# One order by expert in place of three epochs, in units of four blocks, with six of eight row transfers on ScalarE

## The chip, the core and the metric

The kernel runs on one core of one Trainium2 chip. The core has TensorE (PE, matmul), VectorE (DVE), ScalarE (ACT), GpSimd (POOL) and SyncE (SP), each with its own instruction stream, and 16 DMA engines that all of SP's, ScalarE's and GpSimd's transfers share. The metric is the device time of one execution in microseconds; the shown time before is the median of three runs.

## The reference, cut to what matters

Two perceiver layers on 2048 tokens of width 256 (32 batches of 64). Everything up to the last block is the same before and after. The last block is a mixture of experts:

```python
logits = x @ router_w.T + expert_bias[None, :]          # 160 experts
probs = jax.nn.sigmoid(logits)
top_w, top_idx = jax.lax.top_k(probs, 8)
top_w = 2.5 * top_w / (jnp.sum(top_w, axis=-1, keepdims=True) + 1e-09)
combine = zeros.at[arange(T)[:, None], top_idx].set(top_w)
h1 = jax.nn.silu(jnp.einsum('th,eih->eti', x, w_gate))  # 128 wide
routed = jnp.einsum('eti,ehi->th', h1 * combine.T[:, :, None], w_down)
out = x_in + routed + jax.nn.silu(x @ w_gate_shared.T) @ w_down_shared.T
```

So 16384 pairs of a token and an expert are to be computed, and each token's eight results are weighted and summed. The experts' shares are uneven: some experts get over a thousand tokens, 49 get none.

## The kernel before

**Up to the expert stage.** phase1 and phase2 work through 16 tiles of 128 tokens, in an order that due times written into the code set (weave). While the router runs, GpSimd scatters each token's normalized row eight times into xs_d, a buffer in HBM of 416 pages of 64 rows (L727); a page belongs to one expert and is given out when the expert needs it, and column 256 of a row holds the number of its pair. count_pages finds each page's expert. order_pages sorts the pages by a key of expert and page number and writes two tables of words on one partition: table[0], which weight block each place loads (L790, L791), and table[1], which page each place reads (L795).

**Places, slots and turns.** There are 416 places: 13 turns over 32 slots. A slot is 128 x 512 words of SBUF that hold one expert's gate and down weights (256 KB). Consecutive pages in the sorted order go to one slot in consecutive turns, so that a slot that stays with its expert need not load again: table[0] then holds a number over 1000 and the transfer is skipped whole (bounds_check). Before, the pages are sorted within three epochs, those given out by tiles 0 to 7 first (nine turns), then those of tiles 8 to 11 and of tiles 12 to 15 (two turns each); count_pages adds 256 to the key of pages that come after an epoch (the marks called jump), and an expert has pages in several epochs.

**The expert loop.** It goes by doubles (two blocks of two pages, 104 of them; slots m % 8 * 4 and on). For each: turn transposes the gathered rows (L983) and VectorE copies them (L987); up is the gate product with two matmuls side by side in the array's halves (L998), then Silu on ScalarE (L1003); flip transposes (L1010) and VectorE copies (L1014); down is the second product (L1023), VectorE copies it to y (L1029), and GpSimd scatters it by pair number into y_d in HBM (two a double, L1033). Step m of the loop issues down(m-4), flip(m-3), up(m-1) and turn(m); banks alternate, so each engine waits for the one two doubles back. weigh gathers the routing weights on VectorE between them (L1043).

**Who issues what.** For two doubles SP issues, in this order: three row transfers (68 KB each, L953, after a load of three words into registers, L950), then a load of eight words (L894) and eight weight transfers (L897), the latter when the slots' last down is done (D.wait). ScalarE issues the other five row transfers, those of double m + 6 at the head of step m:

```python
for m in range(DOUBLES + DOWN):
    if m + AHEAD < DOUBLES:
        rows_act(m + AHEAD)
```

**The sum.** A tile's eight rows of y_d are read into SBUF (1 MB), weighted and added to X, and the tile is stored. Since all rows of tiles 0 to 7 are done after the first epoch, these eight are read inside the loop (read_early, at set steps) and added there by VectorE, three instructions a step (add_early, L1094). Tiles 8 to 11 are read when their doubles are done, tiles 12 to 15 behind the last scatter (L1155 to L1159). Of the last eight tiles VectorE adds five (L1180) and TensorE three, by matmuls with diagonal matrices that ScalarE made (spread, L1060).

Of the kernel before, what the change touches and what calls it, by code (L numbers as in the profile page):

```python
# [8 lines left out]
I32 = mybir.dt.int32  # L9
U32 = mybir.dt.uint32  # L10
# [17 lines left out]
DEEP = SLOTS // 4  # L28
AT_ONCE = 2
# [5 lines left out]
EARLY = 2  # L35
EPOCH_KEYS = 256
EPOCHS = ((8, 9), (4, 2), (4, 2))
# [186 lines left out]
def phase2(nc, a, turns, keys_values, routes, rings, sem, bank, X, XN, ident, small, dchain, pool_waits, resident, kT, vv, qs, qb, bg2, sc):  # L224
# [5 lines left out]
    with ph:  # L230
# [52 lines left out]
        jump = sb("jump", [P, EXPERTS])  # L283
# [20 lines left out]
        link(dve.memset(jump[:, :], 1.0))  # L304
        dve.memset(jump[:, EXPERTS - 1:EXPERTS], float(EPOCH_KEYS + 1 - EXPERTS)).then_inc(s_set, 1)
# [13 lines left out]
        for e in (pe, dve, pool):  # L319
            e.wait_ge(s_set, 12)  # L320
# [411 lines left out]
        def count_pages(j):  # L732
            yield 273.00
            few, many = P * TOPK * j // PAGE, (P * TOPK * (j + 1) + EXPERTS * (PAGE - 1)) // PAGE
            ends_epoch = [sum(tiles for tiles, _ in EPOCHS[:n + 1]) - 1 for n in range(len(EPOCHS))]
            mark = ones_e if j == TILES - 1 else jump if j in ends_epoch else owner
            unsure = [c for c in range(CHUNKS) if P * (c + 1) > few and (P * c < many or j in ends_epoch)]
            for n, c in enumerate(unsure):
                last = dve.scalar_tensor_tensor(out=(late[:, :], spot[:, 0, :])[n % 2], in0=ends[j % 2][:, 1:], scalar=page[:, c:c + 1],
                                                in1=mark[:, :], op0=ALU.is_le, op1=ALU.mult, accum_out=counts[:, c, j:j + 1])  # L740
                if n % 2 and c < unsure[-1]:
                    link(last)
            R.done(j, "dve", last, "counted")
            R.wait(dve, "counted", j)

        def order_pages():
# [35 lines left out]
            grid = lambda v, at, turns: v[:, at * SLOTS:(at + turns) * SLOTS].rearrange("o (s t) -> o s t", s=SLOTS)  # L782
            by_turn = lambda v, at, turns: v[:, at * SLOTS:(at + turns) * SLOTS].rearrange("o (t s) -> o s t", s=SLOTS)
            dve.wait_ge(s_pages, 2)
            link(dve.tensor_copy(key, bank[7][0:1, 0:PAGES]))
            link(dve.tensor_scalar(owners, key, PAGE_BITS, EPOCH_KEYS - 1, ALU.logical_shift_right, ALU.bitwise_and))
            link(dve.tensor_tensor(same[:, 1:], owners[:, 1:], owners[:, 0:PAGES - 1], ALU.is_equal))
            at = 0
            for _, turns in EPOCHS:
                dve.tensor_copy(by_turn(table[0], at, turns)[:, :, 0:1], grid(owners, at, turns)[:, :, 0:1])  # L790
                dve.scalar_tensor_tensor(out=by_turn(table[0], at, turns)[:, :, 1:], in0=grid(same, at, turns)[:, :, 1:], scalar=1000.0,  # L791
                                         in1=grid(owners, at, turns)[:, :, 1:], op0=ALU.mult, op1=ALU.add)
                for half in range(2):
                    first, some = half * BLOCKS + at * SLOTS // 2, turns * SLOTS // 2
                    last = dve.tensor_scalar(table[1][:, first:first + some].rearrange("o (t d) -> o d t", t=turns),  # L795
                                             key[:, at * SLOTS:(at + turns) * SLOTS].rearrange("o (d h t) -> o d h t", h=2, t=turns)[:, :, half, :],
                                             (1 << PAGE_BITS) - 1, None, ALU.bitwise_and)
                at += turns
# [5 lines left out]
            load_weights(nc, a, table, range(EARLY), w, s_w)  # L804
# [86 lines left out]
def load_weights(nc, a, table, doubles, w, s_w):  # L891

    sp, first = nc.sync, 4 * doubles[0]
    _, which = nc.values_load_multi_w_load_instructions(table[0][0:1, first:first + 4 * len(doubles)], engines=[mybir.EngineType.SP])  # L894
    for m in doubles:
        for k in range(4):
            sp.dma_start(w[m % DEEP * 4 + k], a["wexp"][bass.ds(which[4 * m + k - first], 1)].rearrange("a p n -> (a p) n"),  # L897
                         bounds_check="skip_entire_dma").then_inc(s_w[m % DEEP], 16)


def experts(nc, a, sem, bank, ident, table, xs_d, y_d, X, XN, tops, rates, spots, wts, spare, rings, dchain, out):


    flat = lambda v: v.rearrange("p m n -> p (m n)")
    pe, dve, act, pool, sp = nc.tensor, nc.vector, nc.scalar, nc.gpsimd, nc.sync
    UP, FLIP, DOWN, AHEAD, WEIGHED = 1, 3, 4, 6, 9
    FETCHED, RESULTS, HELD = 16, 6, 4
    ex, pT, xw, slot_id, w, xgT, (hidden, h), s_rows, s_table, s_w = rings
    ph = ExitStack()
    with ph:  # L910
# [13 lines left out]
        whole, partial, half_k = (8, 9, 11, 12, 14), (10, 13, TILES - 1), TOPK // 2  # L924
        diagonals = [(t, k) for t in partial for k in range(half_k if t == TILES - 1 else TOPK)]
        room = flat(xw[1][:, :, :]), flat(xw[0][:, :, :])[:, 512 * 3:]
        diag = [buf[:, n * P:(n + 1) * P] for buf in room for n in range(buf.shape[1] // P)]
        by_rows = lambda v: v.rearrange("p (k n) -> p k n", k=TOPK)
        early = [XN[:, 0:8, :], XN[:, 8:16, :], by_rows(flat(spots[:, :, :])[:, 0:TOPK * DIM])]
        final = [by_rows(flat(pT[:, 4 * z:4 * z + 4, :])) for z in range(2)]  # L930
        final += [by_rows(xg[:, 4 * z:4 * z + 4, :, :].rearrange("p d g n -> p (d g n)")[:, 0:TOPK * DIM]) for z in range(4)]
        g = [early[t % 3] for t in range(10)] + final
        s_early, s_final, s_added = [sem(f"s_early_rows{z}") for z in range(3)], [sem(f"s_final_rows{z}") for z in range(2)], sem("s_added")

        held = {}

        def load(m):
            for n in range(m, m + AT_ONCE):
                D.wait(sp, "pe", n - DEEP)
            load_weights(nc, a, table, range(m, m + AT_ONCE), w, s_w)  # L940

        def room_for(queue, m):
            gone = m - FETCHED
            if gone >= 0:
                T.wait(queue, "pe", gone)
                queue.wait_ge(s_y[gone % RESULTS], (gone // RESULTS + 1) * 32)

        def numbers(engine, half, block, n):
            first = half * BLOCKS + block
            return nc.values_load_multi_w_load_instructions(table[1][0:1, first:first + n], engines=[engine])[1]  # L950

        def fetch(queue, m, g, half, page):
            queue.dma_start(xg[half * PAGE:(half + 1) * PAGE, m % FETCHED, g, :], pages[bass.ds(page, 1)].rearrange("a p n -> (a p) n"),  # L953
                            bounds_check="skip_entire_dma").then_inc(s_g[m % FETCHED], 16)

        def rows_sp(m):
            upper = numbers(mybir.EngineType.SP, 0, 2 * m, 3)
            room_for(sp, m)
            for g in range(2):
                fetch(sp, m, g, 0, upper[g])  # L960
            room_for(sp, m + 1)
            fetch(sp, m + 1, 0, 0, upper[2])

        def rows_act(m):
            if m % 2 == 0:
                held["lower"] = numbers(mybir.EngineType.Activation, 1, 2 * m, 4)
                room_for(act, m)
                for g in range(2):
                    fetch(act, m, g, 1, held["lower"][g])
            else:  # L970
                upper = numbers(mybir.EngineType.Activation, 0, 2 * m + 1, 1)
                room_for(act, m)
                for g in range(2):
                    fetch(act, m, g, 1, held["lower"][2 + g])
                fetch(act, m, 1, 0, upper[0])

        def turn(m):
            bk = bank[m % 2]
            pe.wait_ge(s_g[m % FETCHED], (m // FETCHED + 1) * 64)
            T.wait(pe, "dve", m - 2)  # L980
            for c in range(2):
                for g in range(2):
                    last = pe.transpose(bk[:, (2 * c + g) * P:(2 * c + g + 1) * P], xg[:, m % FETCHED, g, c * P:(c + 1) * P], ident[:, :])  # L983
            T.done("pe", last)
            T.wait(dve, "pe", m)
            U.wait(dve, "pe", m - HELD)
            T.done("dve", dve.tensor_copy(xgT[m % HELD], bk[:, :]))  # L987

        def up(m):
            bk = bank[2 + m % 2]  # L990
            pe.wait_ge(s_w[m % DEEP], (m // DEEP + 1) * 64)
            T.wait(pe, "dve", m)
            U.wait(pe, "act", m - 2)
            for g in range(2):
                for c in range(2):
                    for half in range(2):
                        at = (2 * c + g) * P + half * PAGE
                        last = pe.matmul(bk[half * PAGE:(half + 1) * PAGE, g * P:(g + 1) * P], xgT[m % HELD][:, at:at + PAGE],  # L998
                                         w[m % DEEP * 4 + 2 * g + half][:, c * P:(c + 1) * P], start=(c == 0), stop=(c == 1))
# [905 lines left out]
```

## Time and profile before

| what | value |
|---|---|
| median of three runs | 1464.85 us (1459.95 to 1466.56) |
| the profiled execution, its own time | 1461.56 us |
| its span, first to last instruction | 1460.1 us |
| mean granted TensorE clock | 0.957 of full speed |
| PE / DVE / ACT / POOL busy | 89% / 68% / 39% / 38% |
| bytes moved by DMA | 198.04 MB |

Busy shares are means over stages that are limited by different things; the expert stage runs from about 1041 us to the end, and what is said of it is read from windows of that stage. PE busy is modelled, since matmuls overlap. An instruction of a queue (SPq, ACTq) is the issue of a transfer, not its flight. A DMA share over 1 means that all 16 engines had work all the time.

### The profile page before, as it was taken

What the parts mean: (1) busy time and instruction counts of PE and PEld (TensorE: products, weight loads), DVE (VectorE), ACT (ScalarE), POOL (GpSimd) and SP (SyncE); (2) the same over time, 40 slices, a digit from 0 to 9 for tenths busy, and PEclk for the clock granted to TensorE, in tenths of its full rate; (3) what the DMA queues carried; (4) which work ended last, traced back from release to release, by engine and by line L of the source; (5) the groups of instructions that cost most, each with busy time, mean ns of one, the idle gap of its engine ahead of it and who ended that gap; (6) DMA issues with size and microseconds to landing.
All of it is one profiled execution on the core that took longest, in us unless ns stands there. A gap on an engine that the chain in (4) does not pass through costs nothing. (4 is left out here: it accounts for less than half of the span.)

```text
span 1460.1 us, 34391 instructions
## 1 busy us (share of the span) xinstructions
PE 1297.7 (89%) x11447; PEld 879.7 (60%) x11447; DVE 992.3 (68%) x2798; ACT 574.2 (39%) x1696; POOL 547.8 (38%) x721
## 2 busy tenths in 40 slices
PE   7999999999998689898999898987578989988894
PEld 4666666666665466666666666665355656655563
DVE  3766566566665458888878888876456666764796
ACT  3544455455444365666655665643001111111110
POOL 1010110111010114565655565655235555655463
PEclk9999999999999799999999999997799999999997
DMA  8432313232410001111112111113699999989875
GB/s 255 153 109 80 115 66 107 88 115 73 136 51 1 30 16 56 50 57 53 58 62 68 50 61 50 44 51 109 188 305 314 315 305 293 300 275 285 249 235 196
DMA packets 132798, 198.04 MB, mean 136 GB/s; under 512 B 24165, under 2 KB 91396, under 8 KB 130704
## 3 DMA queue, kind: packets, MB, share of 16 engines
q1 hardware_dynamic: 66672, 110.22, 24.7%
q10 hardware_dynamic: 49824, 50.96, 11.4%
q0 software_dynamic: 16128, 34.67, 7.0%
q8 instruction: 94, 1.54, 0.5%
q14 instruction: 80, 0.66, 0.1%
HBM read 184.59 MB, written 78.25 MB: 180 GB/s over the span
## 5 line engine op out<-in xcount | busy, mean ns | idle before, releaser
L1033 POOL DMA_INDIRECT y_d<-y,xg x208 | 208.2, 1001 | 196.2 <-DVE y L1029 163.1
L1003 ACT ACTIVATE ex<-bank 128x256 f32<-128x256 f32 x104 | 40.0, 384 | 344.3 <-PE bank L998 255.9
L987 DVE COPY ex<-bank 128x512 f32<-128x512 f32 x104 | 71.9, 691 | 122.8 <-PE bank L983 117.4
L727 POOL DMA_INDIRECT xs_d<-xw,slot_id x128 | 132.9, 1039 | 36.6 <-issue 31.2
L426 ACT ACTIVATE ex<-bank,nmC 128x256 f32<-128x256 f32 x256 | 119.8, 491 | 8.6 <-DVE nmC L420 8.1
L439 PE MATMUL bank<-ident,ex 128*128 128x128 f32 x512 | 81.3, 283 | 26.9 <-DVE pTC L445 12.8
L439 PEld LDWEIGHTS bank<-ident,ex 128*128 128x128 f32 x512 | 57.4, 142 | 73.8 <-issue 31.3
L420 DVE TENSOR_REDUCE nmC<-bank 128x2 f32<-128x512 f32 x128 | 81.9, 684 | 8.0 <-PE bank L411 7.9
L983 PE MATMUL bank<-ident,xg 128*128 128x128 f32 x416 | 72.9, 301 | 11.9 <-DMA xg<-xs_d 11.6
L1029 DVE COPY y<-bank 128x512 f32<-128x512 f32 x104 | 71.6, 688 | 11.1 <-PE bank L1023 7.5
L1666 POOL COPY recxB<-recB 128x128 f32<-128x128 f32 x32 | 8.4, 292 | 175.5 <-DVE recB L1661 175.5
L1327 POOL TENSOR_TENSOR stB<-stB,small 128x1 f32<-128x1 f32 x32 | 20.2, 632 | 140.9 <-DVE stB L1324 140.9
L1464 ACT ACTIVATE sm<-sm,nm 128x256 f32<-128x256 f32 x128 | 63.5, 500 | 15.8 <-DVE nm L1456 15.8
L1356 PE MATMUL bank<-cT,wk0a 128*128 128x512 f32 x128 | 62.0, 608 | 7.0 <-DMA wk0b<-in_wk0b 7.0
L983 PEld LDWEIGHTS bank<-ident,xg 128*128 128x128 f32 x416 | 46.7, 148 | 31.7 <-issue 17.8
L1380 PE MATMUL bank<-wv0a,cT 128*128 128x512 f32 x128 | 60.3, 593 | 0.1
L411 PE MATMUL bank<-kTC,qxC 32*128 32x256 f32 x512 | 50.0, 426 | 10.2 <-ACT ex L426 9.8
L426 ACT ACTIVATION_READ_ACCUMULATOR ex<-bank,nmC 128x1 f32 x256 | 56.8, 222 | 0.0
L219 ACT COPY vvC<-bank 128x512 f32<-128x512 f32 x32 | 17.2, 589 | 92.4 <-PE bank L214 92.4
L445 ACT COPY pTC<-bank 128x512 f32<-128x512 f32 x80 | 48.0, 639 | 9.3 <-PE bank L439 9.3
L1456 DVE CUSTOM_DVE_ANT_0 sm<-bank,mb 128x256 f32<-128x256 f32 x128 | 49.2, 422 | 3.3
L1327 POOL TENSOR_TENSOR stA<-stA,small 128x1 f32<-128x1 f32 x16 | 8.8, 549 | 109.6 <-DVE stA L1324 109.6
(382 smaller groups left out, 3375.0 us busy)
## 6 DMA issues: line engine op xcount, KB each, us to landing
xs_d<-zeros ACTq DMA_DIRECT2D x16, 1768.0 KB, 7.1
pTC<-in_wexp SPq DMA_DIRECT2D x104, 256.0 KB
xg<-xs_d ACTq DMA_DIRECT2D x260, 68.0 KB
cT<-in_ctx SPq DMA_DIRECT2D x32, 512.0 KB, 3.8
wh<-in_wexp SPq DMA_DIRECT2D x52, 256.0 KB
cT<-in_wexp SPq DMA_DIRECT2D x52, 256.0 KB
kTC<-in_wexp SPq DMA_DIRECT2D x52, 256.0 KB
vvC<-in_wexp SPq DMA_DIRECT2D x52, 256.0 KB
```

Source lines behind the costliest of these rows:

```text
L411: last = pe.matmul(bank[hp][:, 256 * b:256 * b + 256], qx[z][rows, m, b, :, :].rearrange("p h t -> p (h t)"), kT[z][rows, m, 256 * b:256 * ...
L420: D.done(i, "dve", dve.tensor_reduce(nm[:, u, :], bank[hp][:, :].rearrange("p (b n) -> p b n", b=2), AX.X, ALU.max, negate=True), f"m{u}")
L426: last = act.activation(ex[:, u, 256 * b:256 * b + 256], bank[hp][:, 256 * b:256 * b + 256], ACT.Exp, bias=nm[:, u, b:b + 1], accum_out=su ...
L439: last = pe.transpose(bk[:, q * P:(q + 1) * P], ex[:, u, q * P:(q + 1) * P], ident[:, :])
L727: pool.indirect_dma_start(out=xs_d, out_offset=bass.IndirectOffsetOnAxis(ap=slot_id[z][:, k:k + 1], axis=0), in_=xw[z][:, k, :], in_offset ...
L983: last = pe.transpose(bk[:, (2 * c + g) * P:(2 * c + g + 1) * P], xg[:, m % FETCHED, g, c * P:(c + 1) * P], ident[:, :])
L987: T.done("dve", dve.tensor_copy(xgT[m % HELD], bk[:, :]))
L1029: D.done("dve", dve.tensor_copy(y[:, n, :, :].rearrange("p g n -> p (g n)"), bk[:, :]))
L1033: pool.indirect_dma_start(out=y_d, out_offset=bass.IndirectOffsetOnAxis(ap=who, axis=0), in_=y[:, n, g, :], in_offset=None, bounds_check=l ...
L1356: pe.matmul(bank[m][:, :], wka[:, m * P:(m + 1) * P], cT[z][:, 0, :], start=True, stop=False)
L1380: pe.matmul(bank[q][:, :], cT[z][:, 0, q * P:(q + 1) * P], wva[:, :], start=True, stop=False)
L1464: last = act.activation(sm[:, j, n, :], sm[:, j, n, :], ACT.Exp, bias=nm[:, h:h + 1], scale=-1.0, accum_out=sums[:, h:h + 1])
```

## The change

The epochs go: pages are sorted once, by expert and page, and 13 turns run over one order. A step handles a unit of four blocks (two doubles); turn and down still go by doubles, up, Silu and flip by a unit. Register loads are of four words (SP, rows), eight (SP, weights) and eight (ScalarE, rows). SP issues two of a unit's eight row transfers, ScalarE six, those of unit m + 2 behind the Silu of unit m. No tile is read or added inside the loop: all 16 are read behind the last scatter, through a ring of eight places, ten added by VectorE in pairs, six by TensorE, whose 48 diagonals ScalarE makes behind the last down.

```diff
-DEEP = SLOTS // 4
-AT_ONCE = 2
+DEEP = SLOTS // 8
-EARLY = 2
-EPOCH_KEYS = 256
-EPOCHS = ((8, 9), (4, 2), (4, 2))
+UNITS = DOUBLES // 2
+AT_SP = 2
...
-            mark = ones_e if j == TILES - 1 else jump if j in ends_epoch else owner
-            unsure = [c for c in range(CHUNKS) if P * (c + 1) > few and (P * c < many or j in ends_epoch)]
+            unsure = [c for c in range(CHUNKS) if P * (c + 1) > few and P * c < many]
...
+            dve.wait_ge(s_rows[0], 16 * TOPK * TILES // 2)
+            by_slot = lambda v: v.rearrange("o (u k t) -> o u k t", u=DEEP, k=8)
+            unit_major = lambda v: v.rearrange("o (t u k) -> o u k t", u=DEEP, k=8)
...
+            link(dve.scalar_tensor_tensor(out=same[:, 1:], in0=same[:, 1:], scalar=1000.0, in1=owners[:, 1:], op0=ALU.mult, op1=ALU.add))
+            own, old, at_rows = (by_slot(v) for v in (owners, same, key))
+            dve.tensor_copy(unit_major(table[0])[:, :, :, 0:1], own[:, :, :, 0:1])
+            dve.tensor_copy(unit_major(table[0])[:, :, :, 1:], old[:, :, :, 1:])
+            last = dve.tensor_scalar(unit_major(table[1]), at_rows, (1 << PAGE_BITS) - 1, None, ALU.bitwise_and)
...
+def load_numbers(nc, engine, words, m, n):
+
+    return nc.values_load_multi_w_load_instructions(words[0:1, 8 * m:8 * m + n], engines=[engine])[1]
+
+
+def load_weights(nc, a, which, m, w, s_w):
+
+    for k in range(8):
+        nc.sync.dma_start(w[m % DEEP * 8 + k], a["wexp"][bass.ds(which[k], 1)].rearrange("a p n -> (a p) n"),
+                          bounds_check="skip_entire_dma").then_inc(s_w[m % DEEP], 16)
...
-    UP, FLIP, DOWN, AHEAD, WEIGHED = 1, 3, 4, 6, 9
-    FETCHED, RESULTS, HELD = 16, 6, 4
+    FLIP, DOWN, AHEAD, WEIGHED = 1, 2, 2, 12
+    FETCHED, RESULTS, HELD = 16, 6, 2
...
         def load(m):
+            page = load_numbers(nc, mybir.EngineType.SP, table[1], m, 4)
             room_for(sp, m)
+            for k in range(AT_SP):
+                fetch(sp, m, k // 2, k % 2, page[k])
+            if m:
+                which = load_numbers(nc, mybir.EngineType.SP, table[0], m, 8)
+                D.wait(sp, "pe", 2 * (m - DEEP) + 1)
+                load_weights(nc, a, which, m, w, s_w)
 
         def rows_act(m):
+            page = load_numbers(nc, mybir.EngineType.Activation, table[1], m, 8)
+            room_for(act, m)
+            for k in range(AT_SP, 8):
+                fetch(act, m, k // 2, k % 2, page[k])
...
         for m in range(AHEAD):
             rows_act(m)
-        rows_sp(0)
-        rows_sp(2)
-        for m in range(EARLY, DOUBLES, AT_ONCE):
+        for m in range(UNITS):
             load(m)
-            if m + 2 < DOUBLES:
-                rows_sp(m + 2)
-            if m in when_read:
-                read_early(when_read[m])
...
+        for m in range(UNITS + DOWN):
+            if m < UNITS:
+                turn(m)
             if DOWN <= m:
                 down(m - DOWN)
+            if FLIP <= m < UNITS + FLIP:
                 flip(m - FLIP)
+            if m < UNITS:
+                up(m)
+                if m + AHEAD < UNITS:
+                    rows_act(m + AHEAD)
+                for b in range(4 * m, 4 * m + 4):
+                    weigh(b)
...
+        for t in range(TILES):
+            gone = t - RING
+            if gone >= 0:
+                if sums[gone] == "p":
+                    sp.wait_ge(s_mix, place[gone] + 1)
+                else:
+                    sp.wait_ge(s_sum[place[gone] % 2], (place[gone] // 2 + 1) * TOPK)
+            queue = act if t < RING and t % 2 else sp
+            if t < TILES - 1:
+                queue.dma_start(g[t % RING], mine[t]).then_inc(s_row[t % RING], 16)
```

In the new step up(m) ends with the Silu of unit m on ScalarE, so rows_act(m + 2) stands behind it in ScalarE's stream.

## Rows read from the trace of the kernel before

**Rows 1.** Page: bytes per slice of 36.5 us, and the costliest group (busy, mean)

```profile
GB/s 255 153 109 80 115 66 107 88 115 73 136 51 1 30 16 56 50 57 53 58 62 68 50 61 50 44 51 109 188 305 314 315 305 293 300 275 285 249 235 196
...
L1033 POOL DMA_INDIRECT y_d<-y,xg x208 | 208.2, 1001 | 196.2 <-DVE y L1029 163.1
```

**Rows 2.** Windows: length; PE, PEld, DVE, ACT, POOL busy; PEclk, DMA share, GB/s

```profile
1060.00:1220.00 160.00, 139.46 (x1316) 89.68 (x1312) 100.94 (x297) 17.05 (x45) 83.74 (x86) 0.95 1.05 310
1220.00:1300.00 80.00, 72.51 (x712) 47.53 (x714) 53.35 (x159) 9.22 (x24) 45.88 (x48) 0.98 0.93 286
1380.00:1420.00 40.00, 39.06 (x390) 25.34 (x390) 37.92 (x79) 7.31 (x21) 26.42 (x26) 1.00 0.78 225
```

**Rows 3.** Line L1029, the y copies: ns, first and last start

```profile
L1029 DVE COPY y<-bank x104: 682/688/693, 1063.4 to 1429.6; 128x512 f32<-128x512 f32 x104
```

**Rows 4.** Chain that ended last, 1106 to 1111: start, us, what

```profile
1106.99 1.02 PE bank L998 x16
...
1109.98 1.02 PE bank L998 x15
```

**Rows 5.** Chain that ended last, 1264 to 1300, SP's queue

```profile
1265.00 0.67 SPq L950
...
1267.85 0.53 SPq L894
...
1268.55 0.35 SPq L897
...
1269.62 0.08 SPq L897
...
1271.84 0.67 SPq L950
```

**Rows 6.** Page, DMA queues: packets, MB, share (SP's queue)

```profile
q1 hardware_dynamic: 66672, 110.22, 24.7%
```

**Rows 7.** Timeline 1286 to 1306, ScalarE and its queue: start, us

```profile
1289.67 0.38 ACT L1003 ACTIVATE ex<-bank 128x256 f32<-128x256 f32 x1 [4.78 <-DMA y_d<-y,xg]
...
1290.21 1.13 ACTq L953 DMA_DIRECT2D xg<-xs_d  x2
...
1293.47 1.80 ACTq L953 DMA_DIRECT2D xg<-xs_d  x3
```

**Rows 8.** DMA issues of the whole span: KB each, us to landing

```profile
pairs<-in_c_pairs SPq DMA_DIRECT2D x1, 64.0 KB, 2.5
```

**Rows 9.** DMA queues (q1 SP, q10 ScalarE), 1290.2:1292.4, 1293.4:1295.9, 1295.9:1298.4

```profile
q1 hardware_dynamic: 248, 0.46, 64.1%
...
q10 hardware_dynamic: 2, 0.00, 0.3%
...
q10 hardware_dynamic: 13, 0.01, 1.8%
...
q10 hardware_dynamic: 281, 0.25, 34.1%
```

**Rows 10.** Timeline 1034 to 1036, VectorE: first table word, and what follows

```profile
1034.26 0.18 DVE L790 COPY bh<-bothC 1x32 int32<-1x32 int32 x1
...
1035.79 2.65 DVE L860 TENSOR_TENSOR X<-bank,X 128x512 f32<-128x512 f32 x4
```

**Rows 11.** Timeline 1433 to 1447: last scatter, last reads, the sums

```profile
1433.39 4.44 POOL L1033 DMA_INDIRECT y_d<-y,xg  x1 [0.30 <-issue]
...
1438.99 0.80 SPq L1076 DMA_DIRECT2D xg<-y_d  x2
...
1445.98 0.48 DVE L1180 SCALAR_TENSOR_TENSOR X<-xg,wts,X 128x256 f32<-128x256 f32 x1 [8.98 <-DMA xg<-y_d]
1446.38 0.48 DVE L1180 SCALAR_TENSOR_TENSOR X<-pTC,wts,X 128x256 f32<-128x256 f32 x1
```

**Rows 12.** Line L1060, the diagonals: ns, first and last start

```profile
L1060 ACT ACTIVATE xw<-ident,wts x20: 392/392/393, 1333.8 to 1402.0; 128x128 f32<-128x128 f32 x20
```

**Rows 13.** Window in which SP's queue read y alone, columns as in rows 2

```profile
1419.00:1424.00 5.00, 4.35 (x48) 2.84 (x47) 4.86 (x12) 0.77 (x2) 3.18 (x4) 1.00 1.02 407
```

More of the change, by code:

```diff
@@ L888, in wait, with experts @@
             eng.wait_ge(self.sem[e], b + 1)
[L891 to L904, printed above, removed]
+def load_numbers(nc, engine, words, m, n):
[4 more added lines that the diff above has]
+                          bounds_check="skip_entire_dma").then_inc(s_w[m % DEEP], 16)
+def experts(nc, a, sem, bank, ident, table, xs_d, y_d, X, tops, rates, spots, wts, spare, rings, dchain, out):
     pe, dve, act, pool, sp = nc.tensor, nc.vector, nc.scalar, nc.gpsimd, nc.sync
-    UP, FLIP, DOWN, AHEAD, WEIGHED = 1, 3, 4, 6, 9
-    FETCHED, RESULTS, HELD = 16, 6, 4
+    FLIP, DOWN, AHEAD, WEIGHED = 1, 2, 2, 12
+    FETCHED, RESULTS, HELD = 16, 6, 2
     ex, pT, xw, slot_id, w, xgT, (hidden, h), s_rows, s_table, s_w = rings
@@ L929, in experts @@
[L929 to L935, printed above, removed]
@@ L937, in load @@
-        def load(m):
[L938 to L957, printed above, removed]
-            room_for(sp, m)
[L959 to L962, printed above, removed]
@@ L964, in rows_act @@
-        def rows_act(m):
[L965 to L975, printed above, removed]
@@ L977, in turn @@
-        def turn(m):
[L978 to L987, printed above, removed]
+        sums = "ddp" * 5 + "p"
@@ new lines, in experts, with room_for, fetch @@
+        diags = [t for t in range(TILES) if sums[t] == "p"]
+        diag = [buf[:, n * P:(n + 1) * P] for buf in spare for n in range(8)]
+        def room_for(queue, m):
+            for gone in range(2 * m - FETCHED, 2 * m + 2 - FETCHED):
+                if gone >= 0:
+                    queue.wait_ge(s_y[gone % RESULTS], (gone // RESULTS + 1) * 32)
+                    T.wait(queue, "pe", gone)
+        def fetch(queue, m, g, half, page):
+            queue.dma_start(xg[half * PAGE:(half + 1) * PAGE, (2 * m + g // 2) % FETCHED, g % 2, :], pages[bass.ds(page, 1)].rearrange("a p n -> (a p) n"),
+                            bounds_check="skip_entire_dma").then_inc(s_g[m % (FETCHED // 2)], 16)
@@ new lines, in turn @@
+        def turn(m):
+            pe.wait_ge(s_g[m % (FETCHED // 2)], (m // (FETCHED // 2) + 1) * 128)
+            for d in (2 * m, 2 * m + 1):
+                bk = bank[d % 2]
+                T.wait(pe, "dve", d - 2)
+                for c in range(2):
+                    for g in range(2):
+                        last = pe.transpose(bk[:, (2 * c + g) * P:(2 * c + g + 1) * P], xg[:, d % FETCHED, g, c * P:(c + 1) * P], ident[:, :])
+                T.done("pe", last)
+                T.wait(dve, "pe", d)
+                U.wait(dve, "pe", m - HELD)
+                T.done("dve", dve.tensor_copy(xgT[d % 4], bk[:, :]))
@@ L1008, in flip @@
             V.wait(pe, "dve", m - 2)
-            for g in range(2):
+            for g in range(4):
                 last = pe.transpose(bk[:, g * P:(g + 1) * P], hidden[m % HELD][:, g * P:(g + 1) * P], ident[:, :])
@@ L1012, in flip @@
             V.wait(dve, "pe", m)
[L1013 to L1014 removed]
+            D.wait(dve, "pe", 2 * (m - HELD) + 1)
+            V.done("dve", dve.tensor_copy(h[m % HELD], bk[:, :]))
         def down(m):
[L1017 removed]
             V.wait(pe, "dve", m)
[L1019 to L1024 removed]
@@ L1147, in experts @@
-        D.wait(sp, "pe", DOUBLES - DEEP + 1)
-        for t in (10, 11):
-            read(sp, t)
-        for t in range(6):
-            sp.wait_ge(s_added, TOPK * (t + 1))
-            store(sp, t)
-        for queue in (sp, act):
-            landed(queue, DOUBLES)
-        read(sp, 12)
-        read(act, 13)
-        read(sp, 14)
-        read(act, TILES - 1, slice(0, half_k))
-        read(act, TILES - 1, slice(half_k, TOPK), s_late)
-        for t in range(6, EARLY_TILES):
-            sp.wait_ge(s_added, TOPK * (t + 1))
-            store(sp, t)
@@ L1164, in experts @@
-        pe.wait_ge(s_diag, len(diagonals))
-        for n, t in enumerate(partial):
-            bk = bank[n]
+        mine = y_d.rearrange("(t p k) n -> t p k n", t=TILES, p=P)
+        outs = out.rearrange("(t p) n -> t p n", p=P)
+        place = {t: sums[:t].count(sums[t]) for t in range(TILES)}
+        for queue in (sp, act):
+            for n in range(RESULTS):
+                queue.wait_ge(s_y[n], 32 * ((DOUBLES - n - 1) // RESULTS + 1))
+        for t in range(TILES):
+            gone = t - RING
+            if gone >= 0:
+                if sums[gone] == "p":
[5 more added lines that the diff above has]
+                queue.dma_start(g[t % RING], mine[t]).then_inc(s_row[t % RING], 16)
+            else:
+                queue.dma_start(g[t % RING][:, 0:TOPK // 2, :], mine[t][:, 0:TOPK // 2, :]).then_inc(s_row[t % RING], 16)
+                queue.dma_start(g[t % RING][:, TOPK // 2:TOPK, :], mine[t][:, TOPK // 2:TOPK, :]).then_inc(s_late, 16)
@@ L1167, in experts @@
+        for n in range(len(diag)):
+            spread(n)
+        for t in diags:
+            n, bk = place[t], bank[place[t] % 4]
+            pe.wait_ge(s_diag, (n + 1) * TOPK)
+            if n >= 4:
+                pe.wait_ge(s_copy, n - 3)
             pe.matmul(bk[:, 0:DIM], ident[:, :], X[:, t, :], start=True, stop=False)
-            arrived(pe, t)
-            ks = [k for tile, k in diagonals if tile == t]
-            for k in ks:
-                last = pe.matmul(bk[:, 0:DIM], diag[diagonals.index((t, k))], g[t][:, k, :], start=False, stop=(k == ks[-1]))
+            pe.wait_ge(s_row[t % RING], used[t % RING] + (t // RING + 1) * 16)
+            mine_k = TOPK // 2 if t == TILES - 1 else TOPK
+            for k in range(mine_k):
+                last = pe.matmul(bk[:, 0:DIM], diag[n * TOPK + k], g[t % RING][:, k, :], start=False, stop=(k == mine_k - 1))
@@ L1172, in experts @@
             last.then_inc(s_mix, 1)
-        for i in range(0, len(whole), 2):
+        pairs = [t for t in range(TILES) if sums[t] == "d"]
+        for i in range(0, len(pairs), 2):
             for k in range(TOPK):
-                for z, t in enumerate(whole[i:i + 2]):
+                for z in range(2):
+                    t = pairs[i + z]
                     if k == 0:
-                        arrived(dve, t)
-                    if i or k:
+                        dve.wait_ge(s_row[t % RING], used[t % RING] + (t // RING + 1) * 16)
+                        if i:
+                            dve.wait_ge(s_sum[z], i // 2 * TOPK)
+                        prev = X[:, t, :]
+                    else:
@@ L1849, in program @@
                kT, vv, *prepared[0:3], sc)
-        experts(nc, a, sem, bank, ident, table, xs_d, y_d, X, XN, tops, rates, spots, wts, spare, rings, dchain, out)
+        experts(nc, a, sem, bank, ident, table, xs_d, y_d, X, tops, rates, spots, wts, spare, rings, dchain, out)
 def lay_out(i):
```

178 lines of the change are left out of this document (53 added, 125 removed).

## The prediction

> **What bounds the kernel now.** I read the page's DMA slices first [rows 1]: the last third of the span, from 1041 us on, is the expert stage, at 200 to 315 GB/s while everything before moves about 60. The change lies in that stage and in the sum behind it; phase 1 and the attention layers are untouched. Then the windows of the stage [rows 2]: up to 1220 us the DMA share is 1.05, so the transfers bound it; from 1220 to 1300 neither they nor PE is full; from 1380 on PE is (39.06 of 40 us). The y copy (L1029) counts doubles, units of two blocks: 104 between 1063.4 and 1429.6 us, 3.56 us each, 7.11 for two [rows 3]. The chain of waits says what the floor is: where it runs on PE alone, one double follows the other after 2.99 us (1106.99 to 1109.98), so 5.98 for two [rows 4]. Where it leaves PE in the middle of the stage it runs through SP's own instructions: between two register loads L950 lie 6.84 us, 1265.00 to 1271.84, in which SP issues three row transfers and eight weight transfers [rows 5]. So two doubles cost 6.84 by SP, more by DMA while the loads are dense, and 5.98 by PE.
>
> **What the change removes: loads.** A slot skips a load when its next page is of the same expert. I routed the reference's tokens by its formulas and laid out the pages as the code does: 329 of 416 pages hold rows, the three epochs load 200 weight blocks (32, 21, 18, 17 in the first four turns), one order by expert 129 (26 in the first, 7 to 12 in every later turn). The trace agrees with the 200: SP's queue moved 110.2 MB [rows 6], some 58 of them keys, rows, y and constants, which leaves 52 = 200 x 0.262. So 71 loads, 18.6 MB, go: 60 us of transfers at the 310 GB/s of the bound stage [rows 2], but worth only what lies above the next limit. After it a unit (two doubles) moves 0.56 MB of rows, 0.32 of y and about 0.55 of weights, 1.43 MB; at 310 GB/s that is 4.6 us, below PE's 5.98. DMA is then a bound only in the first turn.
>
> **SP.** A skipped weight transfer takes 0.08 us and one that loads 0.35, each with some 0.19 around it; a row transfer about 0.65 with what surrounds it [rows 5, 7]. Per unit SP loses one row transfer (0.65) and the three-word load becomes one of four; the spans between L950s held about five loads, the new order has two. 6.84 - 0.65 - 3 x 0.27 = 5.4 us, below PE. If the four-word load is no cheaper and the loads stay at five it is 6.2. SP leaves the path, and then waits for slots (four units deep, as before).
>
> **ScalarE, where a wait is added.** Six of a unit's eight row transfers go to ScalarE, and they move: before, the rows of double m+6 were issued at the head of step m, six doubles (18 us) ahead. Now those of unit m+2 stand behind Silu of unit m, and that waits for the last matmul of up(m). From there the first transfer starts 0.54 us after Silu's start [rows 7], I take 0.6 for the eight-word load; three transfers take 1.80, so their starts lie 0.66 apart, and the sixth starts 0.6 + 5 x 0.65 = 3.85 us after Silu. It lands L later. Only then may PE begin turn(m+2), and PE works in order: down(m), flip(m+1) and up(m+2) stand behind it, 5.98 us in all. So two units cannot take less than 3.85 + L + 5.98 + 0.1, and a unit takes the larger of 5.98 and (9.9 + L)/2. L decides. Lower bound: 64 KB on a quiet queue landed in 2.5 us [rows 8], which gives 6.2. Upper bound: in mid stage three transfers issued from 1293.47 to 1295.27 had moved 13 packets by 1295.9, and theirs came between then and 1298.4 [rows 9]; the last started at about 1294.8, so L was some 3.5 by the packets and 4 at most with the semaphore behind them, and the unit 6.7 to 6.95. The new DMA load, 1.43 MB in some 6.3 us, is 227 GB/s, that of the window 1380:1420 (225, share 0.78) and not of 0.93 [rows 2]; nearer the quiet end. I take L = 2.8, a unit of 6.35 us.
>
> Why L rises: the two transfers issued at 1290.21 moved two packets until 1292.4 while SP's queue moved 248 [rows 9]; they stood behind a burst of weights. The new order puts SP's burst behind down (the slot comes free there) and ScalarE's behind up, some 2.5 us later, which speaks for less collision. The Trainium skill has another rule ("DMA: Bandwidth & Descriptors", section "Queues, rings and completion order"): each DMA engine goes round the queues that have work, packet by packet. By that rule a small transfer would not stand behind another queue's burst, L would stay low and the unit at PE's 5.98, 18 us less than my sum; the two packets in 2.2 us contradict it here.
>
> **Start of the stage.** Units 0 to 3 need 26 loads (6.8 MB) and four units of rows (2.2 MB) from 1036.8 us on: 9.0 MB at 310 GB/s are 29 us, to 1066, and unit 3's own PE work of 6: its up ends at about 1072. The table is written in four longer DVE instructions instead of twelve small ones, which took from 1034.26 to 1035.79 [rows 10]; I take no difference, since as many words pass. At most it is that 1.5 us, on the path to the first weight load. The added wait for rows of tile 14 is over long before tile 15's, on which both queues wait anyway. The columns that count_pages no longer visits were DVE work in a phase bound by PE: nothing.
>
> **Drain.** From the last up to the landing of y: eight scatters of the last two units and about two left over, each 1.0 + 0.30 [rows 1, 11], 12 us, and the last one from its start to the first read 5.6 (1433.39 to 1438.99) [rows 11]: 17.8.
>
> **The tail.** Before, eight tiles are summed inside the loop and four more read before the end, so that 4.2 MB of y and 1.05 of output remain: 21.1 us from 1438.99 to 1460.1. Now all sixteen tiles (16.8 MB) are read and 2.1 MB stored behind the last scatter. Reads of y run at 407 GB/s [rows 13]. Scaled: 5.24 MB are 12.9 us, leaving 8.2 of latency and last sums; 18.9 MB are 46.4, with the 8.2 54.6. DVE's sums stay under it: ten tiles in five pairs of sixteen instructions 0.40 apart [rows 11], 32 us; the eight ring places come free at about 13, 23 and 29 us, before the queue runs dry. ScalarE's 48 diagonals, 0.39 each [rows 12], 19 us, now stand behind the last down; they hide under the reads, and would show from the first stores on if the reads were shorter than that. The stores overlap some reads: I take 53 (bounds 48 and 60), 32 more than before. The DVE adds that leave the loop give nothing back: they stood beside a PE that was full [rows 2].
>
> **Sum.** 1072 + 48 x 6.35 (305) + 17.8 + 53 = 1447.8 us of span, against 1460.1. The profiled execution took 1461.56 and the median of the runs is 1464.85, 4.75 above the span; so 1452.
>
> **Rivals.**
> - *The rows come late (slower).* Place: ScalarE's transfers behind Silu. With L = 4, as in mid stage [rows 9], a unit takes 6.95, 48 units 334, and the time is 1481. It decides from L = 3.3 on (a unit of 6.62, 1465). For it: the lead shrinks from six doubles to about one unit less the issue; against it: the lighter DMA.
> - *PE's floor.* L up to 2.0, a unit of 5.98: 287 us, 1434. For it: the bursts fall apart in phase, and the skill's round-robin rule, named above, would give it. Against it: even a quiet 64 KB took 2.5.
> - *The tail is dearer.* At the stage's 310 GB/s [rows 2] the 18.9 MB take 61 us, 14.6 more: 1467. Against it: 407 GB/s was measured on these very reads [rows 13]. The Trainium skill ("DMA: Bandwidth & Descriptors", section "Bandwidth") gives about 358 GB/s of HBM for a core, between the two; by it I estimate 6 us more than my sum, and the row is above it.
> - *The loads were hidden anyway.* Then the loop would keep its 7.11 per two doubles and the tail alone be added, 1497; the share of 1.05 and SP's 6.84 speak against it, and I count it with the late rows.
>
> **How the numbers follow.** Chances: my sum with L from 2.5 to 3.2, 1445 to 1462, 0.46; rows late 0.23; PE's floor 0.21; dearer tail 0.10. Half a per cent, 7.3 us, is about what a measurement of this kernel can tell from no change; faster means below 1457.5, slower above 1472.2. Of the first case 0.31 lies below and 0.15 within; PE's floor is all faster; of the late rows 0.19 is slower and 0.04 within; of the tail 0.07 within and 0.03 slower. That is 0.52, 0.26, 0.22. The range 1432 to 1482 takes in the floor and the late rows and leaves out what ends beyond either; the likeliest case alone has 1445 to 1462.
>
> **What would show it.** Right: the first y copies come earlier than 8 per 35 us, SP's register loads wait for PE, in the steady stage turn's first transpose waits for xg (DMA or its queue, ScalarE) some 0.4 us in a unit, units come 6.2 to 6.6 us apart, and some 53 us of y reads follow the last scatter at over 400 GB/s. Wrong: units over 6.65 apart (late rows), PE without a gap (floor), weights still waited for outside the first turn (then the load count or the slots' lead is wrong), or DVE instead of DMA setting the tail.

## The result and the profile after

The changed kernel takes 1514.79 us, median of ten runs (1503.32 to 1522.45), against 1462.55 for the kernel before in ten runs beside it (1458.28 to 1466.56). The ratio is 1.0355, 95% interval 1.0325 to 1.0385: slower. The prediction said 1452 us, 1432 to 1482. The profiled execution took 1522.65 us, with a span of 1521.2, more than any of the ten; what is said of stages below is read from it. One execution of 1542.91 us here and one of 1515.65 us of filled_wait below ran in a slower state, at a lower granted clock, and are left out.

The page first: the bytes in its slices, SP's queue, the chain by line, and the group of PE with the costliest wait.

```profile
GB/s 246 167 98 109 65 96 91 111 77 110 77 49 28 15 19 48 59 68 52 59 48 66 66 52 41 45 104 199 189 181 159 189 214 189 202 185 197 207 188 349
...
q1 hardware_dynamic: 50992, 84.84, 17.8%
...
DMA xg<-xs_d 7%; ACTq L924 5%; PE bank L991 5%; PE bank L965 3%; PE bank L950 3%; DMA pTC<-y_d 2%; PE bank L977 1%; ACT ex L970 1%; PE bank L1090 0%; POOL y_d L1001 0%; DVE y L1106 0%; DMA y_d<-y,xg 0%; ACTq L881 0%; SPq L1075 0%; ACTq L876
...
L950 PE MATMUL bank<-ident,xg 128*128 128x128 f32 x416 | 67.9, 315 | 95.6 <-DMA xg<-xs_d 95.4
```

SP's queue moved 84.84 MB where it had moved 110.22 [rows 6], and the stage runs at 159 to 214 GB/s where it had run at 235 to 315 [rows 1]. The transfers were relieved, and the kernel is slower all the same. The chain names what took over: the rows' landing (xg<-xs_d), 7% of the span, and the queue of ScalarE that issues them (L924), 5%; neither weights nor SP's queue are among its leading entries. PE's transposes of the rows (L950) waited 95 us for them.

The same in windows (columns as in [rows 2]) and in the line of the y copies, L997 now:

```profile
1080.00:1120.00 40.00, 32.61 (x344) 23.81 (x341) 24.12 (x62) 3.47 (x6) 22.21 (x23) 0.94 0.61 177
1120.00:1160.00 40.00, 30.41 (x254) 21.78 (x256) 17.69 (x39) 2.51 (x5) 17.27 (x18) 0.78 0.61 180
...
1400.00:1440.00 40.00, 32.05 (x352) 23.64 (x350) 25.22 (x59) 3.59 (x6) 23.15 (x24) 1.00 0.75 222
...
1480.00:1521.00 41.00, 28.37 (x98) 22.47 (x98) 30.18 (x75) 6.46 (x21) 0.00 (x0) 0.83 0.88 358
```

```profile
L997 DVE COPY y<-bank x104: 679/692/693, 1080.0 to 1459.5; 128x512 f32<-128x512 f32 x104
```

In the loop neither PE (30 to 34 of 40 us) nor DMA (share 0.61 to 0.75) is full: two things wait for each other in turn. The copies give the balance, with the same line of before [rows 3]: the first y copy comes 16.6 us later (1080.0 against 1063.4), the stretch from the first to the last is 13.3 us longer (379.5 against 366.2), and what follows the last copy 31.2 us (61.7 against 30.5). That is 61.1, the difference of the spans. By the prediction's sum the loop would have ended, and the reads of y begun, at 1394.8 us (1072 + 305 + 17.8), 44 us earlier than before [rows 11]; they begin at 1468.2, 29 us later.

One round of that waiting, in the chain that ended last, the sequence of work in which each piece was released by the one before it (start, us, what):

```profile
1253.26 1.92 PE bank L965 x32
1255.20 0.56 ACT ex L970
...
1256.06 0.48 ACTq L924
...
1258.79 0.49 ACTq L924
1259.43 5.01 DMA xg<-xs_d
...
1264.49 1.18 PE bank L950 x8
1265.67 3.43 PE bank L991 x16
1269.10 0.59 PE bank L977 x4
1269.68 1.92 PE bank L965 x32
1271.63 0.60 ACT ex L970
```

The Silu (L970) of one unit starts at 1255.20; behind it ScalarE issues six row transfers, the last at 1259.43; its rows land, and PE's transposes start at 1264.49; down (L991), flip (L977) and up (L965) follow, and the next Silu but one starts at 1271.63. The unit between these two found its rows already there. So two units took 16.43 us. This is one of the longer rounds; the means follow below.

The granted clock within this round (the windows' columns):

```profile
1255.20:1260.50 5.30, 5.30 (x60) 3.94 (x60) 4.77 (x16) 0.60 (x1) 4.04 (x4) 1.00 0.85 246
...
1265.60:1267.40 1.80, 1.80 (x11) 1.04 (x12) 0.93 (x2) 0.00 (x0) 0.00 (x0) 0.50 0.35 77
```

Before the wait PE works at full clock (1.00, 2.4 GHz). Behind a wait of 3.95 us the clock is at 0.50 (1.2 GHz), and down takes 3.43 us instead of the 1.88 of the same sixteen matmuls at full clock (the chain of lead3 below).

### The profile page after: what moved, and what is told of

Its sections match the earlier page's. It is cut to its first block and busy times, and to the rows that moved or that the text cites. A ratio compares the mean times of both kernels' runs of the same rounds, so it can differ in the third digit from the quotient of the medians.

```text
span 1521.2 us, 33973 instructions
## 1 busy us (share of the span) xinstructions
PE 1307.7 (86%) x11501; PEld 916.6 (60%) x11501; DVE 976.4 (64%) x2708; ACT 575.2 (38%) x1675; POOL 544.8 (36%) x721
## 3 DMA queue, kind: packets, MB, share of 16 engines
q1 hardware_dynamic: 50992, 84.84, 17.8%
## 5 line engine op out<-in xcount | busy, mean ns | idle before, releaser
L1001 POOL DMA_INDIRECT y_d<-y,xg x208 | 205.0, 985 | 221.7 <-DVE y L997 173.7
L970 ACT ACTIVATE ex<-bank 128x512 f32<-128x512 f32 x52 | 31.1, 597 | 383.1 <-PE bank L965 366.8
L954 DVE COPY ex<-bank 128x512 f32<-128x512 f32 x104 | 68.2, 687 | 151.7 <-issue 73.3
L950 PE MATMUL bank<-ident,xg 128*128 128x128 f32 x416 | 67.9, 315 | 95.6 <-DMA xg<-xs_d 95.4
L722 POOL DMA_INDIRECT xs_d<-xw,slot_id x128 | 133.4, 1042 | 35.5 <-issue 31.2
L950 PEld LDWEIGHTS bank<-ident,xg 128*128 128x128 f32 x416 | 53.4, 160 | 107.3 <-DMA xg<-xs_d 103.9
L997 DVE COPY y<-bank 128x512 f32<-128x512 f32 x104 | 71.8, 691 | 40.8 <-PE bank L991 38.6
L1254 POOL TENSOR_TENSOR stB<-stB,small 128x1 f32<-128x1 f32 x32 | 20.2, 632 | 140.8 <-DVE stB L1251 140.8
```

Source lines behind the costliest of these rows:

```text
L722: pool.indirect_dma_start(out=xs_d, out_offset=bass.IndirectOffsetOnAxis(ap=slot_id[z][:, k:k + 1], axis=0), in_=xw[z][:, k, :], in_offset ...
L954: T.done("dve", dve.tensor_copy(xgT[d % 4], bk[:, :]))
L997: D.done("dve", dve.tensor_copy(y[:, n, :, :].rearrange("p g n -> p (g n)"), bk[:, :]))
L1001: pool.indirect_dma_start(out=y_d, out_offset=bass.IndirectOffsetOnAxis(ap=who, axis=0), in_=y[:, n, g, :], in_offset=None, bounds_check=l ...
```

## The experiments

From the timeline three times can be read for every unit that waits: when the last of ScalarE's transfers starts, counted from its Silu; how long from there to PE's first transpose (landing); and from that transpose to the unit's Silu (PE). In the changed kernel their means over 28 waiting units (of the 48 from unit 4 on) are 4.37, 4.05 and 6.52 us. The theory is a ring: Silu, issue, landing, turn, down, flip, up, Silu. It closes over as many units as the lead, AHEAD = 2, so a unit cannot take less than (4.37 + 4.05 + 6.52)/2 = 7.47; from the Silu of unit 3 to that of unit 51 it took 7.58. That the two agree proves nothing yet: the three times fill the stretch from one Silu to the next but one without a gap. The test is to change one of them, or the lead, and see whether the time follows. Rival 1: PE's own work sets the unit of four blocks, and the waits are a by-product. Rival 2: DMA brings the rows late however early they are asked for.

**The lead: three, four and one unit instead of two.** One number, nothing else:

```diff
-    FLIP, DOWN, AHEAD, WEIGHED = 1, 2, 2, 12
+    FLIP, DOWN, AHEAD, WEIGHED = 1, 2, 3, 12
```

> ScalarE asks for the rows of unit m+3 behind the Silu of unit m, where the changed kernel asks for those of m+2; nothing else differs. Theory (the rows come too late): the unit lasts (issue 4.5 + landing 4.0 + PE 6.7)/lead, 15.2/3 = 5.1 us, which is below PE's own time, so PE sets it at 5.4 to 6.0 us instead of 7.56. 48 units give back 76 to 104 us: 1411 to 1439 us, and PE waits no more for xg in the loop. Rival 1 (PE's own time of 6.7 to 7.6 us per unit of four blocks sets the pace, the waits are its by-product): 1474 to 1515 us. Rival 2 (DMA: the rows land late however early they are asked for): the waits for xg stay, about 1515 us.

> The same with a lead of four units. Theory: PE sets the unit already at three, so lead4 is within 1% of lead3 (1405 to 1439 us); only rows that still came late at three would show here. Rival 2 (DMA): if landing grows with what is in flight, no better than lead3 or worse.

> The same with a lead of one unit. Theory: the unit lasts issue + landing + PE in full, 4.5 + 3 to 4 + 6.7 to 8 = 14.2 to 16.5 us instead of 7.56: 48 units add 319 to 429 us, 1834 to 1944 us. Rival 1 (PE sets the pace): far less, below 1600 us.

Measured: lead3 1412.9 us, ratio to the kernel before 0.9643 (0.9605 to 0.9681); lead4 1411.65, 0.9646 (0.9608 to 0.9685); lead1 1848.05 (two runs). All three are where the theory put them, and both rivals are far off at lead3. The chain of lead3 in mid loop, then a window and, of its waits from 1080 to 1380 us, that of the same line L950 (us in total, times, longest), with that of the changed kernel from 1080 to 1440 us under it:

```profile
1199.92 1.02 PE bank L950 x8
1200.94 1.88 PE bank L991 x16
1202.82 0.59 PE bank L977 x4
1203.41 1.90 PE bank L965 x32
1205.30 1.02 PE bank L950 x8
```

```profile
1200.00:1240.00 40.00, 40.00 (x442) 30.12 (x443) 31.87 (x84) 4.75 (x8) 29.58 (x30) 1.00 0.92 274
```

```profile
PEld bank L950 <- DMA xg<-xs_d: 1.7, 5, 0.9
...
PEld bank L950 <- DMA xg<-xs_d: 80.0, 27, 5.4
```

The chain is PE alone, a unit every 5.38 us; PE is busy 40.00 of 40 us at clock 1.00; L950's loads of rows into the array waited 1.7 us for them, where in the changed kernel they had waited 80.0. From Silu to Silu lead3's unit is 5.43 us and lead4's 5.40: once the ring is shorter than PE's work, a longer lead adds nothing. With a lead of one the whole ring is one unit:

```profile
1202.48 4.01 DMA xg<-xs_d
...
1206.54 1.97 PE bank L950 x8
1208.51 3.53 PE bank L991 x16
1212.04 0.59 PE bank L977 x4
1212.63 1.92 PE bank L965 x32
1214.57 0.55 ACT ex L970
```

PE does the eight transposes in 1.97 us and the sixteen matmuls in 3.53, against lead3's 1.02 and 1.88; the granted clock of 1200 to 1400 us is 0.74 on average.

**Issue: four of eight transfers on SP.** The lead stays two.

```diff
-AT_SP = 2
+AT_SP = 4
```

> SyncE fetches four of the eight pages of a unit instead of two, ScalarE four instead of six; the lead of ScalarE stays two units. Theory (the last of ScalarE's fetches sets the unit): the last one starts 3.0 us behind the Silu instead of 4.5, so two units take 1.45 us less, 24 times: about 35 us, 1480 us, and PE still waits for xg. Rival 1 (PE): no change, 1515 us. Rival 2 (DMA): no change, since as many rows move.

Measured 1473.19 us, 1.0059 (1.0028 to 1.0089) of the kernel before. The unit is 6.84 us, 0.74 less, as expected; not every part is, though: the last transfer starts 2.87 us behind the Silu, 1.50 earlier (1.45 expected), but landing rose to 4.62 and PE's part fell to 6.13.

**Landing: the changed kernel with the weights of the first turn alone.** A page whose owner is not below that of the page before is taken to be of the same expert; later turns then multiply by the first turn's weights.

```diff
-link(dve.tensor_tensor(same[:, 1:], owners[:, 1:], owners[:, 0:PAGES - 1], ALU.is_equal))
+link(dve.tensor_tensor(same[:, 1:], owners[:, 1:], owners[:, 0:PAGES - 1], ALU.is_ge))
```

> The changed kernel (lead of two units) with the weights of the first turn alone: the 103 later loads (27 MB) are left out, so blocks of later turns are multiplied by the first turn's experts. Rival 2 (DMA: the weights moving at the same time hold the rows up): landing falls from 4.0 us to about 2.5 us, two units from 15.2 to 13.7 us or less, 36 us back, 1479 us or less. Theory in its strict form (issue order and lead alone): the landing is the price of a 68 KB transfer behind five others, 1505 to 1515 us. Both can hold in part: each us of landing is worth 24 us.

Measured 1483.9 us, 1.0132 (1.0088 to 1.0175): between what the two expected, and nearer to rival 2. Landing is 2.72 us instead of 4.05. So about a third of the landing is the price of weights that move at the same time; what stays is near the 2.5 us of a quiet queue [rows 8]. The other two parts moved as well: PE's fell by 0.39, and the last transfer started 0.44 later, which is not explained. Rival 2 holds for the landing and no further: with the weights gone PE still waits for rows in 25 units, and the unit is 6.86 us.

**PE's part: transposes that nothing reads, in the wait.**

```diff
         def turn(m):
+            if m % 2 == 0 and m >= 4:
+                T.wait(pe, "dve", 2 * m - 2)
+                for _ in range(8):
+                    pe.transpose(bank[0][:, 0:P], ident[:, :], ident[:, :])
             pe.wait_ge(s_g[m % (FETCHED // 2)], (m // (FETCHED // 2) + 1) * 128)
```

> The changed kernel (lead of two units); in front of each even unit's wait for its rows PE does eight transposes of 128x128 that nothing reads, 8 x 0.28 = 2.3 us at full clock, inside a wait that lasts 3.6 us on average. If the clock that falls in these waits stretches the work behind them (6.7 us from first transpose to Silu against 5.5 us after short waits), two units lose 0.7 to 1.2 us of their 15.2: 17 to 29 us back, 1486 to 1498 us. If the low clock there costs nothing, 1515 us; if the waits are shorter than the filling, above that.

Measured 1494.87 us, median of three runs (1490.77 to 1502.56), 1.0216 (1.0178 to 1.0253), against 1.0355 (1.0325 to 1.0385) of the changed kernel: within the expected gain. Issue and landing are nearly as they were (4.52, 3.95); PE's part is 6.00 instead of 6.52 and the unit 7.30. The mean clock of the nine windows from 1080 to 1440 us is 0.96 instead of 0.90; one of them, and the same one of the changed kernel under it:

```profile
1200.00:1240.00 40.00, 36.15 (x377) 26.99 (x376) 25.36 (x64) 3.10 (x6) 21.77 (x22) 0.96 0.75 224
...
1200.00:1240.00 40.00, 30.98 (x318) 23.09 (x316) 21.61 (x53) 2.98 (x5) 20.26 (x22) 0.91 0.62 178
```

So the low clock behind the waits is a cost of its own. The medians differ by 20 us, and so do the profiled executions. There 13 of it lie between the Silus of units 3 and 51 (350.6 us against 363.7); 7 lie ahead of unit 3, where no added transpose stands yet, and are not its work. So added work that computes nothing made the loop some 13 us faster. The wait for rows itself is still there, 54.6 us in 26 times against 73.4 in 26 (1080 to 1440 us).

The five kernels with a ring, means of the units that waited (25 to 28 in each, 48 in lead1) in us:

```
kernel        lead  last issue  landing  PE    sum/lead  unit measured
after            2        4.37     4.05  6.52      7.47           7.58
sp4              2        2.87     4.62  6.13      6.81           6.84
few_weights      2        4.81     2.72  6.13      6.83           6.86
filled_wait      2        4.52     3.95  6.00      7.24           7.30
lead1            1        4.24     2.45  7.33     14.02          14.02
```

**The saved loads: lead3 with as many loads as before.**

```diff
-dve.tensor_copy(unit_major(table[0])[:, :, :, 1:], old[:, :, :, 1:])
+dve.tensor_copy(unit_major(table[0])[:, :, 0:3, 1:], own[:, :, 0:3, 1:])
+dve.tensor_copy(unit_major(table[0])[:, :, 3:8, 1:], old[:, :, 3:8, 1:])
```

> lead3 (1413 us) with 206 weight loads instead of 129: in three of each eight block places a turn's weights are loaded again although they are there. That is about what the kernel before loads (200), 20 MB more. If the one order gains by the loads it saves: 72 MB of lead3's loop become 92 MB, at the 310 GB/s of the loop before 297 us instead of 261, up to 36 us more, 1440 to 1450 us. If PE alone sets the loop whatever moves (loads hidden anyway): 1413 us.

Measured 1438.85 us, 0.9847 (0.9817 to 0.9876), 26 more than lead3 and just under the range expected; the unit is 6.07 us. SP's queue moved 105.03 MB, 20.2 more, which is 77 blocks of 0.262 and so the 206 against 129 of the count by routing. A window, and the chain at 1208, where PE waits for a weight block again:

```profile
1160.00:1200.00 40.00, 36.16 (x396) 27.78 (x395) 26.17 (x66) 3.63 (x7) 25.38 (x26) 0.96 1.07 315
```

```profile
1208.26 9.63 DMA kTC<-in_wexp
...
1217.93 2.23 PE bank L966 x27
```

The DMA share is 1.07 at 315 GB/s, as in the first windows of before [rows 2]. So the one order does gain by the loads it saves; the prediction's rival "the loads were hidden anyway" falls.

**The lead in the kernel before.** The same ring, tried where nothing else of the change is present.

```diff
-    UP, FLIP, DOWN, AHEAD, WEIGHED = 1, 3, 4, 6, 9
+    UP, FLIP, DOWN, AHEAD, WEIGHED = 1, 3, 4, 1, 9
```

> The kernel before with ScalarE's rows asked for one double ahead instead of six. In its order up(j) comes a step after turn(j), so the ring from Silu to Silu closes over three doubles: (issue of at most three transfers 1.9 + landing 2.5 to 4 + PE from turn to Silu 3.0)/3 = 2.5 to 3.0 us, at or below PE's 2.99 per double. Theory (a lead costs nothing until that ring is longer than the unit): no change to 1% more, 1460 to 1478 us. Rival (any short lead behind a Silu costs what it cost in the changed kernel): some 50 us more, 1510 us.

> The same with no lead: the rows of double m are asked for in step m. The ring closes over two doubles: (1.1 to 1.9 + 2.5 to 4 + 3.0)/2 = 3.3 to 4.45 us against the 3.56 that a double takes now. Theory: bound by the ring where it is above, 4.1 us as a middle value, 104 x 0.54 = 56 us more, 1520 us; bounds 1470 and 1557. Rival (the rows are no matter in the old order, its bound is weights and SyncE): 1464 us.

Measured: with a lead of one double 1477.62 us, 1.0111 (1.008 to 1.0143), at the upper end of what was expected; with none 1606.99, 1.0965 (1.0912 to 1.1017), 50 above the upper bound. The chain without a lead shows which terms were too small:

```profile
1254.48 0.32 ACT ex L1003
...
1255.65 4.61 DMA xg<-xs_d
...
1260.30 1.12 PE bank L983 x4
1261.42 1.91 PE bank L1023 x8
1263.32 0.37 PE bank L1010 x2
1263.69 1.05 PE bank L998 x16
1264.74 0.02 issue
1264.76 0.32 ACT ex L1003
```

The ring is closed over two doubles, as expected, but takes 10.28 us in this round: issue 1.17, landing 4.61 (priced at 4 at most) and PE 4.46 (priced at 3.0, the work at full clock). The windows give a granted clock of 0.83 there. Two of the terms that were too small in the prediction, landing and PE's part, were too small here as well.

## Why the prediction was wrong

**The step that failed: ScalarE's added wait.** The prediction found the ring and wrote it down, a unit takes the larger of 5.98 and (9.9 + L)/2; the form held when the lead, the issue, the landing and PE's part were changed one at a time. Its terms were mis-sized, all in one direction:

- *Landing*, taken as 2.8 between bounds of 2.5 and 4: 4.05. Without the later weights it is 2.72 (few_weights), so the 1.25 us by which it was short are their traffic. The prediction argued that a mean of 227 GB/s is nearer to the quiet end; the windows show even less, 172 to 222 GB/s, and the landing was still at its upper bound. A mean over 40 us does not say what moves in the 5 us in which the rows are under way. It argued too that SP's burst and ScalarE's would lie some 2.5 us apart; in the round shown SP issued eight weight transfers from 1258.50 to 1260.66, beside ScalarE's six from 1256.06 to 1259.92.
- *PE's part*, taken as 5.98 from doubles that follow one another without a gap [rows 4]: 6.52. The mean hides two cases: 14 of the 28 units took 5.50, less than was taken, after waits of 1.70 us on average, and 14 took 6.90 to 8.43, after waits of 3.69 on average. A row of a full engine was used for an engine that has just waited; filled_wait shows that the clock in these waits costs.
- *Last issue*, taken as 3.85: 4.37. The first transfer starts 0.93 us behind the Silu on average (about 0.85 in most units), not 0.6: the register load of eight words, which starts with the Silu, takes 0.55 us or more on ScalarE. The next ones follow 0.69 apart instead of 0.65.

Together (1.25 + 0.54 + 0.52)/2 = 1.16 us of the 1.23 between 6.35 and 7.58. Over 48 units the 1.23 are 59 us. The rival *rows come late* happened, and was itself too cheap: it raised L alone, to 6.95 a unit.

**The rest of the sum.** The span is 1521.2 against 1447.8. The loop gives 59 of it. The Silu of unit 3, which ends the start, comes at 1090.7 instead of 1072, 18.7 later: the first words of the table are written at 1041.80, 7.5 us later than before [rows 10], and the remaining 11 lie in the first turn, where PE waits 7.7 us for the rows of unit 2, the first that are asked for behind a Silu. The drain is 13.8 instead of 17.8 us: y is read 2.1 us behind the start of the last scatter, not 5.6. With a tail as summed that closes: 1447.8 + 59 + 18.7 - 4.0 = 1521.5. Why the table comes later is open: in eight profiled executions of kernels with the new order it is written at 1035.8 to 1042.6 us, in three with the old at 1034.3 to 1034.7, and the late ones have a lower granted clock from 500 to 640 us (0.91 in the changed kernel, 0.99 before), long ahead of the stage. The one of the eight at 0.99 too (sp4) is at 1035.8, 1.5 us behind the kernel before, and 0.6 of that is an instruction (L782) that now stands ahead of the first words. Some 6 us thus go with the clock; no run isolates it.

**What was right.** *Loads*: SP's queue moved 25.4 MB less; by the count 18.6 of it are the 71 loads, the rest rows and y reads that ScalarE's queue moves now. No wait for weights is left in the loop. *SP* left the path. *The tail* is 53.0 us as summed:

```profile
1466.06 2.09 DMA y_d<-y,xg
1468.20 0.34 SPq L1075
...
1469.53 22.47 DMA pTC<-y_d
...
1498.08 13.45 DMA pTC<-y_d
...
1519.01 0.42 DVE X L1117
```

The reads start at 1468.20 and the span ends at 1521.2. Landing reads are the longest pieces of this chain, not VectorE's sums; they run at 358 GB/s in the window above, not over 400 as the prediction would have it; in lead3 the window 1360 to 1400 us has 387 and the tail is 53.5 (1361.42 to 1414.9). The rule of the Trainium skill that was to make it 6 us dearer ("DMA: Bandwidth & Descriptors", section "Bandwidth", about 358 GB/s for a core, which the section says of two cores that stream from one memory at once) did not: lead3's reads are above it, as [rows 13] were. *PE's floor*: lead3 measures what that rival described, and it lies below: 5.38 us a unit where two doubles took 5.98 [rows 4]. So the new step is itself shorter, which the prediction did not count; which part of it makes the difference was not tried.

**Where the gain went.** With one more unit of lead the change gives 1412.9 us, faster than both kernels. Its balance by the y copies (1073.0 to 1352.7 in the profile of lead3): the first comes 9.6 us later than before, the stretch between is 86.5 shorter, and what follows is 31.7 longer, 45.2 less in all. About 26 us of the loop's gain are the saved loads (loads206_lead3). The tail that comes with giving up the epochs costs about 32, as the prediction had it, and the short lead then took back 102 us (1514.8 against 1412.9).

## What to carry to other kernels

Where a transfer is issued behind an instruction that waits for the consumer's own work, write the ring down: issue, landing and the consumer's work, divided by the lead. Choose the lead so that the result stays well below the consumer's work at full clock. Size the landing from transfers under the same bursts, not from a mean rate, and the consumer's work at the clock it has behind a wait: a ring that waits makes itself longer. When a part that should gain moves the time the wrong way, change the distance of its prefetch before giving it up: here one number was worth 102 us.

## What the runs showed of the hardware

- Small transfers landed late on engines that were not full: 68 KB in 4 us at a DMA share of 0.61 to 0.75, 2.5 us with a lead of one (share 0.34 to 0.38). In the 5.01 us landing shown above (1259 to 1264.5 us) both queues moved side by side:

```profile
q10 hardware_dynamic: 541, 0.47, 32.2%
q1 hardware_dynamic: 400, 0.48, 30.9%
```

  That is closer to the rule of the Trainium skill that the prediction set against two packets in 2.2 us [rows 9] ("DMA: Bandwidth & Descriptors", section "Queues, rings and completion order": the engines go round the queues packet by packet). But the low landing which the prediction drew from that rule did not follow: the queues took turns here, and the landing was 5.01 us.
- The two packets in 2.2 us were weaker evidence against that rule than the prediction took them for. The first packet of ScalarE's first transfer of a unit started 1.26 us behind its issue at the earliest in lead1 and 1.53 in the median, with a DMA share of 0.34 to 0.38. In [rows 9] it came 1.96 us behind the issue at 1290.21, so most of that stretch is a delay that a light load has as well.
- PE's granted clock fell to 0.50 (1.2 GHz) behind waits of a few microseconds, though not behind each: one round before the one shown a wait of 3.30 us was followed by 1.00, and down took its 1.88 us; behind the wait of 3.95 us it took 3.43.
- Register loads do not cost by the word: on SP three words took 0.67 us [rows 5], four mostly 0.28 to 0.30 and eight 0.53; on ScalarE eight mostly took 0.54 to 0.55.
